# Graph layers on one core: where layer 0 places its histogram bins, and which axis of its one-hot is innermost

## The diff under test

In layer 0 the bins of a position are spread over its 14 high and 14 low products: before, bins 0 and 1 came first and one more ahead of each high product. The units' one-hot is written with the eight edges of a partition innermost (targets outside), from a count row that is stored repeated eight times; TensorE's tiles of it are then strided views. The count row of 128 is the head of the fp16 row of 392. The source indices of the loose groups are no longer loaded once and held; three slots are filled in turn, in every layer. `hot_group` of layers 1 to 4 keeps its order of axes.

```diff
+    INDEXES = 3
+    FIRST_BINS = 2
+    def bins_at(slot):
+        return FIRST_BINS + 1 + slot * (PER_WINDOW - FIRST_BINS) // (CHUNK + CHUNK // 2)
-        index_all = sb("index_all", [P, LOOSE, TILES], I32)
+        index_held = sb("index_held", [P, INDEXES, TILES], I32)
-        count_16 = sb("count_16", [P, WINDOW], BF16)
+        count_wide = sb("count_wide", [P, WINDOW, TILES], BF16)
+        count_16 = iota_x[:, 0:WINDOW]
+        onehot_wide = onehot[:, :, :, :].rearrange("p k j w -> p k (j w)")
+        onehot_wide = onehot_wide.rearrange("p k (w j) -> p k w j", j=TILES)
...
+            def index_load(number):
+                i = number % LOOSE
+                slot = number % INDEXES
+                held = TAIL if i == LOOSE - 1 else P
+                of = src[edges + i * GROUP:edges + i * GROUP + held * TILES]
+                if number >= INDEXES:
+                    gathered = number - INDEXES
+                    sp.wait_ge(landed[gathered % 2], (gathered // 2 + 1) * TILES * 16)
+                sp.dma_start(index_held[0:held, slot, :], of.rearrange("(p j) -> p j", j=TILES)).then_inc(index_in[slot], 16)
...
+                        if q - 1 in plan.group_of:
+                            number = layer * LOOSE + plan.group_of[q - 1] + INDEXES
+                            if number < LAYERS * LOOSE:
+                                index_load(number)
...
                 def unit(u):
-                    hot_group(S["summed"], u, UNITS[u][1], u % 2)
+                    reach(dve, S["summed"], u - 1)
+                    dve.tensor_tensor(onehot_wide[:, u % 2, :, :], count_wide[:, :, :],
+                                      of_group(near, UNITS[u][1]).unsqueeze(1).to_broadcast((P, WINDOW, TILES)),
+                                      ALU.is_equal).then_inc(S["onehot_ready"], 1)
...
+                def onehot_nodes(k):
+                    return onehot_wide[:, k, :, :].rearrange("p w j -> p j w")
...
-                    for i in range(PER_WINDOW):
-                        if t < BUILT:
+                    bins = iter(range(PER_WINDOW if t < BUILT else 0))
+                    def bins_until(number):
+                        for i in itertools.islice(bins, max(number - bins_done[0], 0)):
                             sum_bin(t, i)
-                        if has_chunk and i == PER_WINDOW - CHUNK:
-                            chunk_ready(0, t)
-                        if has_chunk and i >= PER_WINDOW - CHUNK:
-                            chunk_high(0, t, i - (PER_WINDOW - CHUNK))
+                            bins_done[0] += 1
+                    bins_done = [0]
+                    bins_until(FIRST_BINS)
+                    if has_chunk:
+                        chunk_ready(0, t)
+                        for i in range(CHUNK):
+                            bins_until(bins_at(i))
+                            chunk_high(0, t, i)
+                    else:
+                        bins_until(PER_WINDOW)
...
-                        high_sums(window[0], k, onehot[:, k, :, :], i % 2)
-                    if has_chunk:
-                        chunk_low(0, t)
+                        high_sums(window[0], k, onehot_nodes(k), i % 2)
+                    for first in range(0, CHUNK, 2):
+                        bins_until(bins_at(CHUNK + first // 2))
+                        if has_chunk:
+                            chunk_low(0, t, first, first + 2)
+                    bins_until(PER_WINDOW)
                     if loose is not None:
-                        low_sums(window[0], k, onehot[:, k, :, :], i % 2)
-                        edge_sums(window[0], k, onehot[:, k, :, :], WINDOW).then_inc(S["summed"], 1)
+                        low_sums(window[0], k, onehot_nodes(k), i % 2)
+                        edge_sums(window[0], k, onehot_nodes(k), WINDOW).then_inc(S["summed"], 1)
```

More of the change, by code:

```diff
@@ L294, in bass_gnn_resnorm @@
                  "part_high part_rest part_mid rows_ready row_done rstd_ready sums_done passages uneven_ready "
-                 "floor zeroed tail_stored keyed keys_out keys_stored line_done index_in "
+                 "floor zeroed tail_stored keyed keys_out keys_stored line_done "
                  "hist_hot hist_summed hist_held prefix_ready cuts_ready cuts_out cuts_in "
@@ L303, in bass_gnn_resnorm @@
         counts_landed = [sem(f"counts_landed{k}") for k in range(SLOTS)]
+        index_in = [sem(f"index_in{k}") for k in range(INDEXES)]
         parts_landed = [sem(f"parts_landed{c}") for c in range(CHUNKS)]
@@ L407, in _ @@
             edges = SCATTERED * GROUP
-            sp.wait_ge(S["cleared"], 7)
+            sp.wait_ge(S["cleared"], 6)
             sp.dma_start(by_group[0:pairs - 1, :],
@@ L424, in _ @@
                          dst[full:E].rearrange("(p j) -> p j", j=TILES)).then_inc(S["dst_in"], 16)
[L425 to L428, removed]
+            def index_load(number):
[7 more added lines that the diff above has]
+                sp.dma_start(index_held[0:held, slot, :], of.rearrange("(p j) -> p j", j=TILES)).then_inc(index_in[slot], 16)
+            for number in range(INDEXES):
+                index_load(number)
             sp.wait_ge(S["prep"], 7)
@@ L610, in _ @@
         def _(pool):
-            pool.iota(count_i[:, 0:P], pattern=[[1, P]], base=0, channel_multiplier=0).then_inc(S["const_i"], 1)
+            pool.iota(count_i[:, 0:COLUMNS], pattern=[[1, COLUMNS]], base=0, channel_multiplier=0).then_inc(S["const_i"], 1)
             pool.wait_ge(S["const"], 2)
@@ L615, in _ @@
             pool.iota(count_i[0:WIDE, 0:P], pattern=[[0, P]], base=0, channel_multiplier=1).then_inc(S["const_i"], 1)
-            pool.wait_ge(S["const"], 6)
-            pool.iota(count_i[:, 0:COLUMNS], pattern=[[1, COLUMNS]], base=0, channel_multiplier=0).then_inc(S["const_i"], 1)
             def gather(layer, k, of_tile):
@@ L644, in _ @@
             pool.wait_ge(S["cuts_in"], 16)
-            pool.wait_ge(S["index_in"], 32)
             is_uneven = pool.value_load(uneven[0:1, 0:1], min_val=0, max_val=1)
@@ L668, in gather_tile @@
                         pool.wait_ge(S["summed"], LOOSE_UNIT_AT[first_plan.group_at[i - 2]] + 1)
+                    if j == 0:
+                        pool.wait_ge(index_in[i % INDEXES], 16 * (i // INDEXES + 1))
                     pool.indirect_dma_start(
                         out=row_parts[:, i % 2, j, :], out_offset=None, in_=tables[0],
-                        in_offset=bass.IndirectOffsetOnAxis(ap=index_all[:, i, j:j + 1], axis=0),
+                        in_offset=bass.IndirectOffsetOnAxis(ap=index_held[:, i % INDEXES, j:j + 1], axis=0),
                     ).then_inc(landed[i % 2], 16)
@@ L692, in _ @@
                         pool.wait_ge(S["summed"], EVEN.first(layer) + i - 1)
-                        gather(layer, i % 2, lambda j: index_all[:, i, j:j + 1])
+                        number = layer * LOOSE + i
+                        pool.wait_ge(index_in[number % INDEXES], 16 * (number // INDEXES + 1))
+                        gather(layer, i % 2, lambda j: index_held[:, number % INDEXES, j:j + 1])
         @block.scalar
@@ L882, in _ @@
             dve.memset(dst_i[:, FULL * TILES:GROUPS * TILES], -1).then_inc(S["cleared"], 1)
-            dve.memset(index_all[:, LOOSE - 1, :], 0).then_inc(S["cleared"], 1)
             dve.memset(pad[:, :], 511.0).then_inc(S["cleared"], 1)
@@ L889, in _ @@
             dve.wait_ge(S["const_i"], 1)
-            dve.tensor_copy(count_16[:, :], count_i[:, 0:P]).then_inc(S["const"], 1)
+            dve.tensor_copy(iota_x[:, :], count_i[:, 0:COLUMNS]).then_inc(S["const"], 1)
             dve.wait_ge(S["const_i"], 2)
@@ L899, in _ @@
             dve.tensor_scalar(deg_row[:, :], count_i[0:WIDE, 0:P], float(ED), None, ALU.is_equal).then_inc(S["const"], 1)
-            dve.wait_ge(S["const_i"], 4)
-            dve.tensor_copy(iota_x[:, :], count_i[:, 0:COLUMNS]).then_inc(S["const"], 1)
+            dve.wait_ge(S["const"], 6)
+            dve.tensor_copy(count_wide[:, :, :], count_16.unsqueeze(2).to_broadcast((P, WINDOW, TILES))
+                            ).then_inc(S["const"], 1)
             dve.memset(mean, 1.0 / D).then_inc(S["const"], 1)
@@ L940, in _ @@
             then(dve.tensor_copy(high_f, high_i))
-            dve.tensor_tensor(hot_low, count_16[:, :].unsqueeze(1).to_broadcast((P, SAMPLES, P)),
+            dve.tensor_tensor(hot_low, count_16.unsqueeze(1).to_broadcast((P, SAMPLES, P)),
                               low_f.unsqueeze(2).to_broadcast((P, SAMPLES, P)), ALU.is_equal).then_inc(S["hist_hot"], 1)
@@ L1097, in add_far @@
                                       ALU.is_ge).then_inc(S["far_prep"], 1)
-                    dve.tensor_scalar(count_far[:, :], count_16[:, :], 1.0, None, ALU.add).then_inc(S["far_prep"], 1)
+                    dve.tensor_scalar(count_far[:, :], count_16, 1.0, None, ALU.add).then_inc(S["far_prep"], 1)
                     dve.wait_ge(S["far_prep"], 3)
@@ L1124, in hot_group @@
```

(26 more changed lines are left out.)

## What the kernel has to compute

```python
def conv(h, W, b):
    m = jnp.concatenate([h[dst], h[src], edge_attr], axis=1) @ W + b
    return jax.ops.segment_sum(m, dst, num_segments=n_nodes)
h = jax.nn.relu(conv(x, W1, b1))
h = jax.nn.relu(conv(h, W2, b2))
return conv(h, W3, b3)          # then residual, _layernorm, two GCN layers, _layernorm
```

## Baseline

| what | us |
|---|---|
| median time of 3 runs (4681.75 to 4690.75) | 4682.87 |
| the profiled execution | 4693.06 |
| its span | 4691.4 |
| busy: TensorE / VectorE / ScalarE / GpSimd | 4255.5 / 2619.0 / 1303.2 / 2830.1 |
| TensorE busy, 1800 to 2000 us (layer 1) | 200.00 of 200 |

### Its profile

One profiled execution on the slowest core, in us unless ns is written; L12 is line 12 of the kernel. 1 busy time (PEld: TensorE's weight loads), 2 busy tenths in 40 slices (PEclk: granted clock), 3 DMA queues, 4 the chain that ended last, 5 costly groups with the idle time before them and its releaser, 6 DMA issues.

```text
span 4691.4 us, 78354 instructions
## 1 busy us (share of the span) xinstructions
PE 4255.5 (91%) x29751; PEld 2077.2 (44%) x29752; DVE 2619.0 (56%) x6899; ACT 1303.2 (28%) x2063; POOL 2830.1 (60%) x2740
## 2 busy tenths in 40 slices
PE   1478888888888889999999999999999999999998
PEld 0233333333333344555554555554455554555554
DVE  5698988888898861222222554554344433454445
ACT  1666665656566650001000111111010101000001
POOL 0475656566655513777774767673777774776664
PEclk7699999999999999999999999999999999999999
DMA  5355555555555558666668666667677778666664
GB/s 61 101 165 176 170 177 164 165 163 167 162 179 166 177 175 232 203 198 193 200 198 226 191 192 191 191 195 209 201 203 210 205 208 236 195 190 192 193 190 131
DMA packets 943556, 861.49 MB, mean 184 GB/s; under 512 B 235004, under 2 KB 887336, under 8 KB 943081
## 3 DMA queue, kind: packets, MB, share of 16 engines
q1 hardware_dynamic: 828552, 727.56, 51.2%
q0 software_dynamic: 74880, 115.33, 9.8%
q10 hardware_dynamic: 39746, 13.52, 1.6%
HBM read 715.92 MB, written 140.26 MB: 182 GB/s over the span
## 4 chain that ended last, share of the span: by engine, by line
PE 72%; DVE 18%; issue 3%; POOL 2%; ACT 1%; DVEq 1%; DMA 1%; SPq 1%; ACTq 0%; POOLq 0%
PE dense_sum L1585 18%; PE pair L1585 15%; PE dense_sum L1616 12%; PE pair L1616 8%; DVE work L1316 5%; DVE work L1314 4%; DVE onehot L1125 4%; PE pair L1577 3%; PE window L1425 2%; PE window L1431 2%; PE conv L1513 2%; POOL row_parts L621 2%; PE side L1498 1%; PE conv L1516 1%; PE pair L1431 1%
## 5 line engine op out<-in xcount | busy, mean ns | idle before, releaser
L1585 PE MATMUL dense_sum<-counts,parts 128*128 128x448 fp8e4 x5880 | 1460.2, 353 | 12.7 <-DVE sums_own L1337 7.8
L621 POOL DMA_INDIRECT row_parts<-table_a,index_all x928 | 965.2, 1040 | 523.3 <-issue 289.8
L621 POOL DMA_INDIRECT row_parts<-table_b,index_all x928 | 962.8, 1038 | 499.7 <-issue 372.4
L841 ACT CAST counts<-pair 128x784 fp8e4<-128x784 f32 x1120 | 880.9, 817 | 420.9 <-PE pair L1577 410.0
L1577 PE MATMUL pair<-work 128*128 128x392 bf16 x2240 | 701.2, 337 | 229.7 <-DVE work L1316 174.7
L1585 PE MATMUL pair<-counts,parts 128*128 128x448 fp8e4 x3920 | 789.9, 353 | 0.0
L1585 PEld LDWEIGHTS dense_sum<-counts,parts 128*128 128x128 bf16 x5880 | 552.7, 98 | 480.7 <-issue 108.7
L1316 DVE TENSOR_SCALAR work<-iota_x,work 128x392 bf16<-128x392 f16 x2240 | 724.1, 323 | 0.0
L669 POOL DMA_INDIRECT row_parts<-table_x,index_all x464 | 619.4, 1335 | 127.0 <-issue 119.0
L1314 DVE TENSOR_SCALAR work<-count,work 128x128 bf16<-128x128 bf16 x2240 | 584.2, 261 | 160.7 <-PE pair L1577 157.0
L1616 PE MATMUL dense_sum<-counts,parts 128*64 128x448 fp8e4 x5880 | 641.1, 358 | 0.0
(11 more groups left out here) (206 smaller groups left out, 2846.8 us busy)
## 6 DMA issues: line engine op xcount, KB each, us to landing
counts<-matrix SPq DMA_DIRECT2D x700, 784.0 KB
matrix<-counts SPq DMA_DIRECT2D x140, 784.0 KB, 3.9
row_parts<-table_a,index_all POOLq DMA_INDIRECT x928
row_parts<-table_b,index_all POOLq DMA_INDIRECT x928
edge_in<-in_edge_attr_dram SPq DMA_DIRECT2D x195, 64.0 KB
table_a<-turned_parts SPq DMA_DIRECT2D x56, 168.0 KB
table_b<-turned_parts SPq DMA_DIRECT2D x56, 168.0 KB
row_parts<-table_x,index_all POOLq DMA_INDIRECT x464
```

Source lines behind the costliest of these rows:

```text
L621: pool.indirect_dma_start(out=row_parts[:, k, j, :], out_offset=None, in_=tables[layer], in_offset=bass.IndirectOffsetOnAxis(ap=of_tile(j) ...
L841: act.copy(to[:, :, :, i, :], pair_bank[number % 2][:, :, 0:COLUMNS].rearrange("p i (b c) -> p i b c", c=SPAN), saturate=False).then_inc(S ...
L1585: pe.matmul(dense_of(layer, batch), parts[:, c * CHUNK + i, 0:2 * D], counts_of(slot, i), start=first, stop=False)
```

## On the chip

Slower: a run takes 6.1% more time than it did.

The changed kernel takes 4972.01 us (median of 4 runs, 4964.94 to 4983.97) against 4686.81 us for the kernel before in the same comparison: a ratio of 1.0611, with a 95% interval of 1.0585 to 1.0637. That is 285 us slower. The profiled execution has a span of 4967.0 us, 275.6 us more than before's 4691.4.

What follows compares the result with a forecast made beforehand. In layer 0 neither TensorE nor VectorE was taken as full, each waiting for the other. Gains of 46 and 40 us less 19 net 67 us of 800, 134 over layer 0: 4550 us, 4450 to 4665 at 8 in 10.

Steps and rivals of the forecast that it cites:

- 30 ns more: Layer 0's edge and window matmuls reading the one-hot at every eighth element: a guessed 30 ns more each, 38 us of TensorE.
- Half of the cost on the path: Layer 0, 600 to 1400 us: of 38 us more TensorE work from strided reading, 19 us lengthen the time.
- the two gains of the forecast: Layer 0, 70 positions: bins spread among low products give 46 us, the shorter one-hot 40 us.
- The rival that the prediction named: Layer 0's strided reading costs 150 ns a matmul, 192 us over 70 positions: 4895 us; chance of slower 0.15.
- The gain of the shorter one-hot: VectorE in layer 0: one-hot falls from 1.21 to some 0.65 us; 56 us saved, perhaps 40 reaching the end.
- The gain of spreading the bins: Layer 0: bins among low products let VectorE work through that phase; half of 92 us idle back, 46.
- the index loads: Loading source indices by groups, in every layer: counted as zero.
- the term without a row behind it: Layer 0's strided one-hot reading by TensorE: guessed 30 ns more a matmul, 38 us, 19 on the path.

## Afterwards

### Why the prediction was wrong

The main cause of the loss is that TensorE now reads the one-hot of 1,024 edges, its moving operand, in steps of 16 bytes. A matmul of 128 columns takes 224 ns of TensorE in place of 56. With tiles that step by 4 bytes, and everything else of the change kept, the kernel took 4583.2 us in a single run; with the contiguous tiles of before and the rest kept, 4659.6 us; the whole change took 4972.0 us, and the kernel before 4686.8 to 4693.9 us. With the old order of the bins and the strided one-hot it took 4956.8 us, so the order of the bins isn't the cause.

**The step that failed: "30 ns more" for a strided matmul.** The prediction had called this a guess, and none of the rows it read prices a step of this kind. It measured 168 ns more (224 less 56). Over layer 0 the 1,568 edge matmuls and the 464 high ones of loose units cost 0.168 us more each, and the 464 low ones 0.073 ((1.08 - 0.40) / 7 against (0.39 - 0.22) / 7 us): 375 us of TensorE. The prediction had put 38 us on every 70 of 140 positions, 76 in all, and half of that on the path.

**Half of the cost on the path: wrong as well.** The prediction put half of the cost, 19 of 38 us, on the path and gave no reason; TensorE's gaps, 67 of 400 us before, were there for the rest. But the two gains of the forecast fill the same gaps. With them in place and a step that costs nothing (4 bytes), 98 us of gaps were left in the 1,441 us in which layer 0 builds bins. With steps of 16 bytes TensorE was busy 452 us longer there; 63 went into gaps and 390 into time. TensorE was full (395 of 400 us), and VectorE's saving became waiting (its bins stood 222.9 us in a stretch of 800, where they had stood 92.3).

**The rival that the prediction named was the right one, and too small.** It had 150 ns more a matmul and 4895 us, with a chance of 0.15 for slower. The pace was near. What it left out is the clock. In the changed kernel the mean granted clock was 0.92 to 0.93 from 300 to 1400 us, and 0.90 from the first bin to the last, where it had been 0.98: behind a chain of strided matmuls it fell to 0.50, and high products then took 0.58 us in place of 0.35. Of the 452 us, the strided matmuls themselves are 376 and the bins and high products at the lower clock 73. It also took the gains at 86 us for 70 positions, 172 over layer 0, where 111 were measured.

**The gain of the shorter one-hot was right.** 0.65 us was expected for one and 0.679 measured, against 1.209. For the time 40 us in 70 positions were expected, 80 over layer 0. Between the kernel with contiguous tiles and long one-hots (4659.6) and the one with 4-byte steps and short ones (4583.2, a single run), which differ in the one-hot's layout alone, there are 76 us. The Trainium skill ("VectorE: DVE Perf Modes", Mode 2×_1P) states two results per cycle where operands have 16 bits, steps of one element and an alignment of 4 bytes. The fall of the compare to 56% of its time agrees.

**The gain of spreading the bins was put too high.** 46 us in 70 positions, 92 over layer 0, were expected; with the spread kept and contiguous tiles put back the kernel gained 34 us. The gaps closed as expected: TensorE's fell by 98 us in layer 0. But TensorE was also busy 54 us longer with the same products. Among bins a low product has 0.14 us until the next matmul starts, in place of 0.10, and some 1,810 of them run in that stretch. The prediction hadn't counted that mixing products of 128 and of 64 columns of weights costs anything.

**Counted as zero, and right: the index loads.** The first bin began at 168.7 us in place of 170.6, and from the last bin to the end it is 2967 us in place of 2964; in the other kernels that load indices by groups it is 2967 to 2974.

Together, the two gains of the prediction would have been 172 us of layer 0; with steps of 4 bytes, where the strided cost vanishes, 111 were measured (4693.85 less 4583.23). Less the 390 us of the strided reading that makes 279 us slower, and 285 were measured. It was the term without a row behind it that turned the sign.

### What to carry to other kernels

A layout that is chosen for the engine that writes a tile is paid by the engine that reads it. Before the innermost axis of a matmul's moving operand is given away, look at the step in bytes that TensorE is left with: here 4 bytes were free, 8 halved and 16 quartered its pace, while the writer had its whole gain with two elements innermost already. And where a forecast hangs on a term that no row prices, its range has to hold the dear case too.

### What the runs showed of the hardware that was not expected

- TensorE's pace in steps through bf16 columns: 57 ns for 128 columns at 4 bytes, 114 at 8, 224 at 16, against 56 contiguous. At 16 bytes it is the same at a granted clock of 1.00 and as the clock falls to 0.50 (2.00 and 2.01 us for eight).
- TensorE's granted clock fell though the profile shows the engine busy: in stretches in which it was busy all the time, mostly with matmuls at a step of 16 bytes, the clock went from 1.00 to 0.76 to 0.50. It was back at 1.00 after bins and high products at the lower level (1.2 GHz). With steps of 8 bytes the clock stayed at 0.98 to 0.99.
- A product with 64 columns of weights cost more among products with 128: 0.14 us until the next matmul starts, in place of 0.10.
- VectorE's compare of two 16-bit operands kept its fast pace with only two contiguous elements in a row (674 ns for 1,024), as with eight (679).
